# Decoder layer on one core: third stack group sent from ScalarE's queue, fewer score tiles ahead of the first unit, end loads and stores reordered

### What is the reference?

```python
def attn(xn):                      # 16 heads of 64, latent of 32, causal
    q = einsum('bld,dhk->blhk', xn, Wq)
    latent = einsum('bld,dc->blc', xn, Wkv_down)
    k = einsum('blc,chk->blhk', latent, Wk_up)
    v = einsum('blc,chk->blhk', latent, Wv_up)
    p = softmax(where(mask, einsum('bqhd,bkhd->bhqk', q, k) / sqrt(64), lowest))
    return einsum('bqhd,hdo->bqo', einsum('bhqk,bkhd->bqhd', p, v), Wout)

x = x + attn(layernorm(x))
x = x + cross_attn(layernorm(x), ctx_768)      # 8 heads of 64
# 8 experts of width 512, top 2 by sigmoid, plus one shared expert
x_flat = layernorm(x).reshape(-1, 128)
out = sq_relu(x_flat @ W_sh_up) @ W_sh_down
for e in range(8):
    out = out + combine[:, e:e+1] * (sq_relu(x_flat @ W_up[e]) @ W_down[e])
return x + out
```

### Which lines change?

The stack of group 2 of the first sequence is issued by ScalarE, ahead of its copy of the maxima, and no longer by SyncE. 15 score tiles instead of 19 stand ahead of the first unit; unit 0 takes 15 score tiles in its slots instead of 11. The combines of the first half of the tokens are done two in a step in four steps of the expert loop, not one in a step in eight. The second half of the tokens is loaded in four transfers of 256 KB instead of two of 512 KB, each with a semaphore of its own, and the first two stores are issued before those loads and not after them. New semaphores tokens_in4 and tokens_in5 are declared.

```diff
--- before.py
+++ after.py
...
@@ -183,15 +183,19 @@
         NS = len(SCORE_TILES)
         PER = [1, 0, 2, 2, 0, 2, 2, 2]
         LEAD = 8
+        PER_FIRST = [1, 2, 2, 2, 2, 2, 2, 2]
+        LEAD_FIRST = NS + LEAD - sum(PER_FIRST)
+        AHEAD = NS + LEAD_FIRST
 
         def score_bank(n):
 
-            return n % 6 if n < NS + LEAD else n % 2
+            return n % 6 if n < AHEAD else n % 2
 
         def score_tiles(u, t):
 
-            lo = NS * (u + 1) + LEAD + sum(PER[:t])
-            return [divmod(n, NS) for n in range(lo, min(lo + PER[t], NS * NU))]
+            per = PER if u else PER_FIRST
+            lo = (NS * (u + 1) + LEAD if u else AHEAD) + sum(per[:t])
+            return [divmod(n, NS) for n in range(lo, min(lo + per[t], NS * NU))]
 
         ITEMS = 8
 
@@ -249,6 +253,12 @@
         ystage = sb_later("ystage", [P, YR, D])
         hs1 = sb_later("hs1", [P, HC, L])
         xg = sb_later("xg", [P, 4, W])
+        TOKEN_TILES = (TB, TB // 2)
+
+        def tokens_in(t):
+
+            return f"tokens_in{t // TB if t < HT else 2 + (t - HT) * 2 // TB}"
+
         shared_h = [qlo[:, :, :].bitcast(F32), hs1[:, :, :]]
         shared_relu_buf = qhi[:, :, :].bitcast(F32)
         gathered_y = probf[:, 0:2 * HT * 2 * D].rearrange("p (i t c d) -> p i t c d", i=2, t=HT, c=2)
@@ -306,6 +316,11 @@
 
         ROOTS = [(0, TB), (TB, NT), (0, NT - TB), (NT - TB, NT), (0, HT), (HT, NT)]
 
+        def stack_parts(b, g):
+
+            return ((0, qhi, "qhi_ready", G * b + g + 1), (LD, qhi, "qhi_ready", G * b + g + 1),
+                    (2 * LD, qlo, "misc_free", MISC[("q", (b, g))] + 1))
+
         @block.sync
         def _(sp):
             def load_x(b, name):
@@ -325,8 +340,7 @@
 
                 if b >= 2 and g == 0:
                     sp.wait_ge(s["scoresT_ready"], ITEMS * G * (b - 1))
-                for row, part, ready, count in ((0, qhi, "qhi_ready", G * b + g + 1), (LD, qhi, "qhi_ready", G * b + g + 1),
-                                                (2 * LD, qlo, "misc_free", MISC[("q", (b, g))] + 1)):
+                for row, part, ready, count in stack_parts(b, g):
                     sp.wait_ge(s[ready], count)
                     for i in range(HG):
                         sp.dma_start(qstack[b % 2][row:row + LD, g * HG + i, :].bitcast(F32),
@@ -339,8 +353,8 @@
                 sp.dma_start(qstack[b % 2][R3:RM, g * HG:(g + 1) * HG, :].bitcast(F32),
                              max_rows[:, u % 2, :].bitcast(F32)).then_inc(s[f"max_rows{u % 2}"], 16)
 
-            for g in range(G - 1):
-                stack(0, g)
+            stack(0, 0)
+            stack(0, 1)
             mrows(0)
             for u in range(NU - 1):
                 b, g = divmod(u, G)
@@ -396,20 +410,28 @@
 
                 for i in range(YR):
                     sp.wait_ge(s[f"slot_y_out{i}"], 16 * len(range(i, tiles, YR)))
-                for b in (2 * hf, 2 * hf + 1):
-                    sp.dma_start(gathered_y[:, hf, b % 2 * TB:(b % 2 + 1) * TB, :, :].rearrange("p j c d -> p j (c d)"),
-                                 ytok[2 * b * L:2 * (b + 1) * L, :].rearrange("(j p c) d -> p j (c d)", p=P, c=2)
-                                 ).then_inc(s[f"tokens_in{b}"], 16)
+                for lo in range(hf * HT, (hf + 1) * HT, TOKEN_TILES[hf]):
+                    hi = lo + TOKEN_TILES[hf]
+                    sp.dma_start(gathered_y[:, hf, lo - hf * HT:hi - hf * HT, :, :].rearrange("p j c d -> p j (c d)"),
+                                 ytok[2 * lo * P:2 * hi * P, :].rearrange("(j p c) d -> p j (c d)", p=P, c=2)
+                                 ).then_inc(s[tokens_in(lo)], 16)
 
             for n in range(ST):
                 load_slots(n)
                 if n == HALF + 7:
                     load_tokens(0, HALF)
-            load_tokens(1, ST)
-            for b in range(B):
+
+            def store(b):
+
                 sp.wait_ge(s["combined"], TB * (b + 1))
                 sp.wait_ge(s["shared_added"], b + 1)
                 sp.dma_start(outv[:, b, :, :], acc[:, b * TB:(b + 1) * TB, :]).then_inc(s["y_out"], 16)
+
+            store(0)
+            store(1)
+            load_tokens(1, ST)
+            store(2)
+            store(3)
             sp.wait_ge(s["y_out"], 16 * B)
 
         @block.gpsimd
@@ -600,6 +622,11 @@
                 misc(use)
             for k in setup[setup1:]:
                 evacuate(k)
+            for row, part, ready, count in stack_parts(0, 2):
+                act.wait_ge(s[ready], count)
+                for i in range(HG):
+                    act.dma_start(qstack[0][row:row + LD, 2 * HG + i, :].bitcast(F32),
+                                  part[i * LD:(i + 1) * LD, 2, :].bitcast(F32)).then_inc(s["qstack_g2b0"], 16)
             misc(("m", 0))
             act.wait_ge(s["slots_zeroed"], 16)
             for u in range(NU):
@@ -857,7 +884,7 @@
 
             for use in FIRST_USES:
                 misc(use)
-            for n in range(NS + LEAD):
+            for n in range(AHEAD):
                 maxes(*divmod(n, NS))
                 if n == NS - 1:
                     split_max(0)
@@ -1081,7 +1108,7 @@
 
             def combine(t):
                 hf, j = divmod(t, HT)
-                dve.wait_ge(s[f"tokens_in{t // TB}"], 16)
+                dve.wait_ge(s[tokens_in(t)], 16)
                 chain(nc.vector.scalar_tensor_tensor(acc[:, t, :], gathered_y[:, hf, j, 0, :], share[:, hf, 0, j:j + 1],
                                                      acc[:, t, :], ALU.mult, ALU.add))
                 nc.vector.scalar_tensor_tensor(acc[:, t, :], gathered_y[:, hf, j, 1, :], share[:, hf, 1, j:j + 1],
@@ -1111,8 +1138,9 @@
                 if k >= 0:
                     dve.wait_ge(s["slot_down_ready"], k + 1)
                     nc.vector.tensor_copy(ystage[:, k % YR, :], ps[:, 6 + k % 2, 0:D]).then_inc(s["slot_y_ready"], 1)
-                    if 0 <= k - (ST - HT) < HT:
-                        combine(k - (ST - HT))
+                    if 0 <= k - (ST - HT) < HT // 2:
+                        combine(2 * (k - (ST - HT)))
+                        combine(2 * (k - (ST - HT)) + 1)
                 if n < ST:
                     dve.wait_ge(s[f"slot_x_in{n % 4}"], 16 * (n // 4 + 1))
                     if n >= YR:
@@ -1237,9 +1265,9 @@
                 if k == 0:
                     pe.wait_ge(s[f"qstack_g{g}b{b % 2}"], 16 * 3 * HG * (b // 2 + 1))
                     pe.wait_ge(s["misc_free"], MISC[("latT", b)] + 1)
-                if nn == NS + LEAD:
+                if nn == AHEAD:
                     pe.wait_ge(s["max_ready"], nn)
-                elif nn > NS + LEAD:
+                elif nn > AHEAD:
                     pe.wait_ge(s["max_ready"], nn - 1)
                 elif nn >= 6:
                     pe.wait_ge(s["max_ready"], nn - 5)
@@ -1263,7 +1291,7 @@
                 w = L - i * P
                 if n == 0:
 
-                    pe.wait_ge(s["max_ready"], NS + LEAD)
+                    pe.wait_ge(s["max_ready"], AHEAD)
                 if t == 0:
                     pe.wait_ge(s[f"max_rows{u % 2}"], 16 * (u // 2 + 1))
                 if n >= 2:
```

### Where does the old version spend its time?

One profiled execution on the slowest core, in us unless ns is written; L12 is line 12 of the kernel. 1 busy time (PEld: TensorE's weight loads), 2 busy tenths in 40 slices (PEclk: granted clock), 3 DMA queues, 4 the chain that ended last, 5 costly groups with the idle time before them and its releaser, 6 DMA issues.

```text
span 475.0 us, 10493 instructions
## 1 busy us (share of the span) xinstructions
PE 422.4 (89%) x3528; PEld 318.8 (67%) x3543; DVE 328.7 (69%) x933; ACT 221.9 (47%) x430; POOL 262.5 (55%) x382
## 2 busy tenths in 40 slices
PE   5866989999999999999999987979589999999950
PEld 5354556667676676667766566868547899999950
DVE  6755656775877767776864569998745567777764
ACT  1331655553556645554754526565156434444410
POOL 8700764766767647777572615545174775555440
PEclk9975989999999999999999999999779999999995
DMA  8432132222122221225002680000011132225106
GB/s 281 170 98 71 36 94 65 64 58 57 43 70 68 69 68 36 53 66 151 3 3 71 167 376 0 1 2 1 8 50 56 51 84 74 68 70 160 59 35 177
DMA packets 31233, 37.24 MB, mean 78 GB/s; under 512 B 5756, under 2 KB 22812, under 8 KB 30796
## 3 DMA queue, kind: packets, MB, share of 16 engines
q1 hardware_dynamic: 28764, 29.31, 22.2%
q0 software_dynamic: 2416, 7.25, 4.0%
HBM read 14.13 MB, written 9.56 MB: 50 GB/s over the span
## 4 chain that ended last, share of the span: by engine, by line
PE 69%; DVE 14%; SPq 6%; issue 4%; DMA 4%; ACT 2%; DVEq 0%; POOL 0%; POOLq 0%
PE ps L1274 10%; PE ps L1252 9%; PE ps L1289 8%; PE ps L1463 7%; PE ps L1473 6%; SPq L332 5%; PE ps L1229 3%; PE ps L1426 3%; PE ps L1417 3%; PE ps L1224 3%; PE ps L1216 3%; PE ps L1203 3%; DVE cstat L1029 2%; DVE cstat L1057 2%; PE ps L1178 1%
## 5 line engine op out<-in xcount | busy, mean ns | idle before, releaser
L621 ACT ACTIVATE probT<-ps 128x1024 f32<-128x1024 f32 (+3 forms) x128 | 88.2, 702 | 72.8 <-PE ps L1274 72.5
L497 POOL TENSOR_SCALAR_AFFINE_SELECT probT<-probT 128x256 f32<-128x256 f32 x128 | 52.2, 408 | 98.8 <-ACT probT L621 98.6
L788 DVE CUSTOM_DVE_ANT_0 ps<-ps,c_V 128x384 f32<-128x384 f32 (+1 forms) x128 | 78.0, 642 | 15.1 <-PE ps L1252 14.9
L1274 PE MATMUL ps<-big,lstack 98*128 98x512 f32 (+3 forms) x256 | 74.0, 380 | 3.8 <-DMA big<-mT 3.5
L1252 PE MATMUL ps<-lstack,big 96*128 96x128 f32 (+3 forms) x256 | 73.8, 387 | 4.0 <-ACT wB L563 2.1
L1274 PEld LDWEIGHTS ps<-big,lstack 98*128 98x128 f32 x256 | 42.1, 195 | 32.1 <-issue 28.4
L491 POOL TENSOR_TENSOR early<-probT 128x768 f32<-128x768 f32 x32 | 58.4, 1825 | 0.0
L537 POOL DMA_INDIRECT y_tokens<-ystage,y_row x39 | 38.1, 976 | 34.9 <-DVE ystage L1113 33.7
L1252 PEld LDWEIGHTS ps<-lstack,big 96*128 96x128 f32 x256 | 48.8, 209 | 4.6 <-DVE negm L788 1.1
L791 DVE TENSOR_REDUCE negm<-ps 128x2 f32<-128x512 f32 (+1 forms) x48 | 31.8, 687 | 27.7 <-PE ps L1255 17.8
L1289 PE MATMUL ps<-probT,latent 128*32 128x128 f32 (+3 forms) x512 | 48.3, 451 | 0.0
(11 more groups left out here) (199 smaller groups left out, 776.8 us busy)
## 6 DMA issues: line engine op xcount, KB each, us to landing
big<-qhi SPq DMA_DIRECT2D x128, 64.0 KB, 2.0
big<-qlo SPq DMA_DIRECT2D x64, 64.0 KB, 2.0
x_slots<-probT POOLq DMA_DIRECT2D x1, 2515.5 KB, 8.3
xg<-x_slots SPq DMA_DIRECT2D x39, 64.5 KB, 2.0
f_up<-in_wup SPq DMA_DIRECT2D x1, 2304.0 KB, 8.8
f_dn<-in_wdown SPq DMA_DIRECT2D x1, 2304.0 KB, 13.7
probT<-y_tokens SPq DMA_DIRECT2D x4, 512.0 KB, 5.1
value_scratch<-c_V SPq DMA_DIRECT2D x8, 154.0 KB
```

Of the source, the lines that this page charges most:

```text
L497: nc.gpsimd.affine_select(out=probT[:, n % PIECES, :, 0:P], in_=probT[:, n % PIECES, :, 0:P], compare_op=ALU.is_ge, fill=0.0, base=0, patt ...
L621: nc.scalar.activation(probT[:, n % PIECES, :, 0:w], ps[:, 2 + 2 * (n % 2):4 + 2 * (n % 2), 0:w], ACT.Exp).then_inc(s["probs_ready"], 1)
L788: nc.vector.tensor_tensor_reduce(sc, sc, mask_add[:, L - w:L], -1.0, -2.0 * NEG, ALU.add, ALU.min, neg_max[:, u % 2, heads[0], j:j + 1]).t ...
L1274: last = nc.tensor.matmul(ps[:, bank, 0:w], lstack[:, b * L + i * P:b * L + (i + 1) * P], qstack[b % 2][:, h, i * P:L], start=True, stop=True)
```

### How fast was the old version?

| | |
|---|---|
| time, median of 3 runs | 475.68 us (475.42 to 476.79) |
| profiled execution: its own time, its span | 476.85 us, 475.0 us |
| busy share of the span: PE, DVE, ACT, POOL | 89%, 69%, 47%, 55% |
| granted TensorE clock, mean | 0.951 |
| granted clock 36 to 45 us, 45 to 50, 50 to 65 | 0.50, 0.58, 1.00 |
| PE busy 27 to 36 us, 36 to 42, 42 to 45 | 5.59 of 9.00 us, 5.09 of 6.00, 0.10 of 3.00 |
| share of the DMA engines 27 to 36 us | 0.38 |
| 64 KB part of a stack, issue to landing | 2.0 us (median) |
| chain of waits: PE, DVE, SyncE's queue | 69%, 14%, 6% of the span |

### What was expected?

The prediction took SyncE's queue to bound the kernel at the start, and VectorE to set the pace in the combine steps at the end. Sum: 475.7 - 1.4 + 1.0 = 475.3 us, range 472.8 to 478.5.

### What happened to the run time?

Change in run time: +1.5%.

The kernel after took 484.86 us (median of 4 executions: 478.96, 484.65, 485.07, 486.05) against 476.0 us before (now 4 executions too, 475.42 to 476.79); the ratio is 1.0151 with a 95% interval of 1.0115 to 1.0187. The profiled execution took 485.07 us, with a span of 483.2 us and a mean granted clock of 0.933 (before 0.951). The prediction was 475.3 us, with 478.5 as its upper bound.

A forecast was written before the change was run, and what follows sets the result against it.

The forecast's parts named there:

- The term at nothing: Between start and end of the kernel: the sum 475.7 - 1.4 + 1.0 held no change there.
- the start's term: Up to the second unit's maxima: first unit 3.4 us sooner, four moved tiles take back about 2, net 1.4 us gained.
- the upside: Start: less TensorE idle time ahead of the first unit lets a throttled clock recover sooner; range's lower end, 472.8 us.
- strongest way to slower: Start: ScalarE's twelve transfers share what carries SyncE's, second group some 3 us later, about 479 us; chance of slower 0.30.
- The strongest rival: Start: second group and its maxima some 3 us later, 3.4 us gain gone, about 479 us; chance of slower 0.30.
- The end: Expert loop and tail: last scatter about 2.2 us later, shorter token load gains 1.2 us, net 1.0 us lost.

### Why was the prediction wrong?

**The main cause of the measured outcome is TensorE's clock.** Of the 8.2 us that the profiled span grew, 6.2 came from a fall to 1.2 GHz in the cross-attention setup, at about 255 us, in code that the change doesn't touch: eight transfers whose issue follows TensorE's values took 16.65 us instead of 10.43. A later execution of the same kernel kept its clock there and took 10.43. Another 3.3 came from a second fall at about 50 us, measured against an execution with the same start parts that kept its clock. Without the two the span would by this sum have been 473.7 us, 1.3 below before; the changed kernel with one unused matrix product more, profiled in an execution with neither fall, spanned 473.7 us too. The times go with the clock: the first four executions had mean granted clocks of 0.933 to 0.940, and the two fastest of twelve later ones, 474.81 and 475.35 us, 0.960 and 0.961. The mean alone does not fix the time (484.65 us at 0.939, 478.96 at 0.940). Only one of the first four was profiled, so for the other three the place of the falls is not shown.

**Against the prediction's sum.** It had three terms: 1.4 us gained at the start, 1.0 lost at the end, and nothing anywhere between. The profiled execution showed 1.2 lost at the start, 0.8 lost at the end, and 6.2 lost in between. The term at nothing is the step that failed most, and the start's term came out with the wrong sign.

**The start: the transfer and the tiles were sized right, the clock was left out.** The prediction said that the maxima's transfer would go out at 39.1 us and the first unit begin at 41.5, and that the four moved tiles take back about 2 us of the 3.4, for 1.4 us gained. They went out at 39.30, the unit began at 41.70, and with the clock up the four tiles took 2.3 us. Even then the second unit's maxima came only 0.65 us earlier than before, half of the 1.4. By the end of the attention that execution was 2.0 us ahead, partly by luck: the kernel before had a short fall of its own between 66 and 70 us (granted clock 0.57), worth 0.8 us, which the prediction did not have. What failed is the step from there to the time: it took the clock of before, high from 50 us on, for granted, and even counted an earlier rise as the upside. In three of the four traces with 15 tiles ahead of the first unit the rise did come earlier. But of the same four, two show the clock high from about 48 us on and two show it low through 50 to 62 us; in the four traces with 19 tiles it was high from 50 us up to 65. By the last maxima of the attention the four with 15 tiles were 2.4 us behind those with 19 and ScalarE's queue, on average: 0.6 where the clock was up, 4.1 where it was low. Timed on one chip, the kernel after took 478.66 us (12 executions) and the same kernel with only the four tiles put back 475.87 us, medians 2.8 us apart, with intervals that overlap.

What brings the start's fall isn't shown. With 15 tiles, VectorE is busy for 3.4 to 3.9 of the 4 us from 46 to 50, with 19 for 1.7 to 2.2, and TensorE waits on its maxima in short gaps. But the gaps do not tell the traces apart: in those 4 us they add up to 0.6 us in the kernel after, and to 0.2 both in the two executions that kept the clock and in one where it stayed low until 64 us.

**The whole: falls elsewhere were left out.** No term allowed for a fall of the clock in stages that the diff doesn't reach, although the page before showed the clock below its full level in slices 29 and 30 (0.7), and at 0.8 in slice 6, which holds the fall at 66 us. The range's upper bound, 478.5 us, lay 6.4 us below the measured median, and even below the prediction's own strongest way to slower, about 479 us. The setup stage's fall was also in the trace of a kernel with the old start and only the end changed (486.24 us, the transfers 16.61 us), so it needs no part of the new start, and the kernel before went above 480 us in 5 of 48 further executions. That the first four executions of the kernel after had three at 484.6 to 486.1, and twelve later ones none above 480.7, stays unexplained; whether the new start makes this fall more likely isn't settled, and neither is what starts it.

**The strongest rival, a delayed second group, did not come.** The fear was that ScalarE's twelve transfers slow SyncE's, so that the second group and its maxima come 3 us later. The second group's score tiles began at 36.50 us, before at 36.29, although both queues were sending. Windows of 2 us, before and after:

```profile
30.00:32.00 2.00, 2.00 (x8) 1.91 (x8) 1.79 (x5) 0.00 (x0) 0.00 (x0) 0.50 0.28 67
32.00:34.00 2.00, 1.58 (x4) 0.67 (x3) 2.00 (x9) 0.00 (x0) 0.00 (x0) 0.50 0.40 101
```

```profile
30.00:32.00 2.00, 2.00 (x11) 1.62 (x10) 1.36 (x2) 0.00 (x0) 0.00 (x0) 0.50 0.83 204
32.00:34.00 2.00, 2.00 (x8) 1.90 (x8) 1.79 (x7) 0.00 (x0) 0.00 (x0) 0.50 0.82 204
```

The DMA engines had room: their share went from 0.40 to 0.82 and the bytes with it. The Trainium skill, page "DMA: Bandwidth & Descriptors", section "Issuing engines are not separate DMA queues", says that transfers issued by several engines run on the same 16 DMA engines and interleave, and that spreading them saves only issue time. The trace agrees with the sharing. Here issue time was the limit: SyncE needed 5.0 us to issue eight transfers of 64 KB, 0.63 each, and with a second issuing engine the rate doubled.

**The end: right, nearly to the tenth.** The prediction said that two combines a step send the last scatter out 2.2 us later, and that the load in pieces gives 1.2 back: 1.0 lost. The traces show 2.0 later and 1.2 back. Over all traces, the five with the new end need 112.3 us on average from the expert loop's first load to the end of the span, the three with the old end 111.4: 0.9 lost. With the end parts alone the kernel took 477.41 us against 476.99 before: a loss too small for the times to show.

What the change is worth by these runs: ScalarE's queue gains 2.4 us (474.56 against 476.99 us), moving the four tiles loses 2.4 by the traces (2.8 by the medians), and the end parts lose 0.9. That leaves about 1 us lost, and the twelve later executions of the whole change are 1.5 above the kernel before (478.66 against 477.12). The 484.86 us measured first are that and, where it was profiled, the 6.2 us of a fall whose trigger these runs do not show.

### What carries over to other kernels?

When work is moved out of an idle wait into a stretch that follows it, price it at both levels of TensorE's clock: in these traces four tiles behind the wait cost 0.6 us where the clock was up and 4.1 where it was low, which was two times in four. When the engine that issues the transfers limits their rate, and the DMA engines have room (a share of 0.40 here), try a second issuing engine, alone, before combining it with a reordering; here that was the only part that gained. When a stage that the diff doesn't touch changes its time, look at the granted clock first, and time the kernel before often enough (here 48 executions) to know how often it goes high by itself.

### What did the runs show of the hardware that was not expected?

- One and the same kernel runs at either level of TensorE's clock in a given stage. The setup stage of the kernel after, at 255 us, was at 0.50 in one execution and at 1.00 in another, 6.2 us apart (16.65 and 10.43 us). The same pair stands between the kernel before and the one with only the end changed, and in both of these TensorE was busy 2.34 of the 3 us from 249 to 252 just ahead.
- The length of the low stretch at the start varies as well: in two executions of the kernel after, the granted clock from 46 to 50 us was 0.93 and 0.50. The Trainium skill, page "TensorE: Matmul & The Clock Gate", section "What's actually happening" of Part 1, calls the number of matmuls done at the low clock at a kernel's start run-variable for one kernel; the traces agree, and show it some 45 us into a kernel.
- The clock rose and fell back within one stretch of work: 0.93 from 46 to 50 us and 0.50 from 50 to 54, though TensorE was busy for 3.35 of the first 4 us and all of the next.
- Two queues side by side moved 204 GB/s where one moved 101, and the second group's score tiles began 0.2 us later (36.50 against 36.29 us).
